# A recurrent layer on one core: TensorE's loop over four steps in place of eight, with x's products in two arms of a branch

## The edit

TensorE's program no longer follows the other engines' turns. A function of four steps (`half_turn`) is written out once for the first four steps, once in a loop, and once for the last four. The loop has an outer counter `n` of 63 turns and an inner one, `later`, of two passes; after each step's H products a branch on `later`, and inside it one on `n`, picks the x products of that gap. The loop's head is put on the first slot of a block of instructions. The other engines keep their turns. The x parts of turns 0 and 1 beyond the first two are made in 384 columns in the banks a to d during the first four steps, copied to the new tile `x_first`, and put into the gates' banks from there, as the later ones are from `x_parts`. Two loads of x move forward in their queue.

```diff
+        x_first = sb("x_first", [P, 6, COLS])
...
+            sp.dma_start(x_plain[:, 0, 2:4], x_t[0][:, 2:4]).then_inc(x_second_loaded, 16)
             for g in range(3):
                 sp.dma_start(wh[g][:], w_h[g]).then_inc(wh_loaded[g], 16)
-            sp.dma_start(x_plain[:, 0, 2:4], x_t[0][:, 2:4]).then_inc(x_rest_loaded, 16)
+            sp.dma_start(x_plain[:, 1], x_t[1]).then_inc(x_rest_loaded, 16)
...
+            def plain_to(q, to):
+                plain(q, lambda rows, lo, hi: to[rows, lo:hi], 0, COLS).then_inc(plain_done, 1)
...
-            def turn(n, ends=True, begins=True):
...
-                for s8 in range(8):
...
+            def half_turn(i, t, x_gap, first=False, end=False):
+                for c in range(4):
                     par, s = divmod(c, 2)
...
+                    recur(R, t + c, c)
+                    if first and c == 0:
+                        plain_to(2, a_bank)
+                    if s == 0 and not first:
                         pe.wait_ge(v_put[par], i)
+                    recur(Z, t + c, c)
...
+                    recur(H, t + c, c)
+                    x_gap(c)
...
+            def plain_gap(c):
+                if c == 0:
+                    pe.wait_ge(x_rest_loaded, 16)
+                elif c >= 2:
+                    pe.wait_ge(bank_ready, c - 1)
+                plain_to(4 + c, (c_bank, d_bank, a_bank, b_bank)[c])
+
+            def batch_begins(c, n):
+                if c == 0:
+                    pe.wait_ge(a_started, n + 1)
+                    pe.wait_ge(x_loaded, 16 * (n + 1))
+                    pe.wait_ge(w_sub_made, 3)
+                    x_products(a_bank, 1, FIRST).then_inc(p1a_done, 1)
...
+            def batch_goes_on(c, n):
+                if c == 0:
+                    pe.wait_ge(z22a_out, n + 1)
+                    x_products(a_bank, 4, FIRST).then_inc(p4a_done, 1)
+                    pe.wait_ge(b_put_d, n + 1)
+                    pe.wait_ge(w_sub3_made, 5)
+                    x_products(d_bank, 6, SECOND).then_inc(p6d_done, 1)
...
+            def batch_gap(c, n, later):
+                with pe.If(later):
+                    with pe.If_lt(pe.to_reg(n), turns - 2):
+                        batch_goes_on(c, n)
+                with pe.Else():
+                    if c == 0:
+                        with pe.If(n):
+                            batch_ends(n)
+                    with pe.If_lt(pe.to_reg(n), turns - 2):
+                        batch_begins(c, n)
...
-            turn_loop(pe, turn)
+            half_turn(0, 0, plain_gap, first=True)
+            with nc.Fori(0, turns - 1, engines=[mybir.EngineType.PE], head_slot={mybir.EngineType.PE: 0}) as n:
+                with pe.Fori(0, 2) as later:
+                    half_turn(2 * n + 1 + later, 8 * n + 4 + 4 * later, lambda c: batch_gap(c, n, later))
+            half_turn(2 * turns - 1, 8 * turns - 4, lambda c: None, end=True)
             project_y(1).then_inc(y_projected, 1)
...
+                if isinstance(n, int) and n < 2:
+                    act.wait_ge(plain_out, 4 * n + p - 1)
+                    return x_first[:, 4 * n + p - 2]
...
+            def keep_plain(q):
+                act.wait_ge(plain_done, q - 1)
+                of = (c_bank, d_bank, a_bank, b_bank)[q % 4]
+                nc.scalar.copy(x_first[:, q - 2], of[:, 0:COLS]).then_inc(plain_out, 1)
```

More of the change, by code:

```diff
@@ L120, in gru @@
         x_first_loaded = sem("x_first_loaded")
+        x_second_loaded = sem("x_second_loaded")
         x_rest_loaded = sem("x_rest_loaded")
@@ L137, in gru @@
         plain_done = sem("plain_done")
+        plain_out = sem("plain_out")
+        bank_ready = sem("bank_ready")
         u_put = [sem("u_put0"), sem("u_put1")]
@@ L253, in _ @@
             load_res(1, 1)
-            sp.wait_ge(x_rest_loaded, 16)
-            sp.dma_start(x_plain[:, 1], x_t[1]).then_inc(x_rest_loaded, 16)
             turn_loop(sp, turn)
@@ L522, in x_products, with plain, plain_to_gates @@
                 return mm
-            def plain(q, cols, ms):
+            def plain(q, to, cols, width):
                 n, p = divmod(q, 4)
                 row, i = divmod(p, 2)
-                par = q % 2
-                for m in ms:
+                for m in range(G):
                     k, j = divmod(m, 2)
                     x = x_plain[:, n, X_RAW[row, k]].rearrange("p (i j q) -> p i j q", i=2, j=2)[:, i, j]
-                    w = w_all[:, 4 + W_RAW[k, cols]].rearrange("p (j t c) -> p j t c", j=2, t=G)[:, j]
+                    w = [w_all[:, 4 + W_RAW[k, l]].rearrange("p (j t c) -> p j t c", j=2, t=G)[:, j] for l in range(2)]
                     for t in range(G):
                         rows = slice(Q * t, Q * (t + 1))
[L535 to L542, removed]
-                return mm
+                        for l in range(2):
+                            lo, hi = max(cols, HALF * l), min(cols + width, HALF * (l + 1))
+                            if lo < hi:
+                                mm = nc.tensor.matmul(to(rows, lo, hi), x, w[l][:, t, lo - HALF * l:hi - HALF * l],
+                                                      start=False, stop=(m == G - 1), skip_group_check=True)
+                return mm
+            def plain_to_gates(q):
+                par = q % 2
+                plain(q, lambda rows, lo, hi: u_bank[par][rows, lo:hi], 0, RH)
+                plain(q, lambda rows, lo, hi: v_bank[rows, P * par + lo - RH:P * par + hi - RH], RH, P)
+            def plain_to(q, to):
+                plain(q, lambda rows, lo, hi: to[rows, lo:hi], 0, COLS).then_inc(plain_done, 1)
             def y_product(at, of, w):
@@ L616, in recur @@
                 mm.then_inc(pre_done[g], 1)
[L618 to L640, removed]
@@ L642, in turn @@
-            def turn(n, ends=True, begins=True):
[L643 to L646, removed]
-                for s8 in range(8):
-                    odd, c = divmod(s8, 4)
-                    i, t = 2 * n + odd, 8 * n + s8
-                    par, s = divmod(c, 2)
[L651 to L658, removed]
+            def half_turn(i, t, x_gap, first=False, end=False):
+                for c in range(4):
+                    par, s = divmod(c, 2)
+                    if s == 0 and not (first and par == 0):
+                        if first:
+                            pass
+                        else:
+                            pe.wait_ge(u_put[par], i)
+                    recur(R, t + c, c)
+                    if first and c == 0:
+                        plain_to(2, a_bank)
+                    if s == 0 and not first:
@@ L659, in turn @@
                         pe.wait_ge(v_put[par], i)
-                    if s == 0 and static and 1 <= q < 7:
-                        pe.wait_ge(v_put[1 - par], (q + 1) // 2)
-                    recur(Z, t, c)
+                    recur(Z, t + c, c)
+                    if first and c == 0:
+                        plain_to(3, b_bank)
                     if c == 0:
@@ L677, in turn @@
                         q2()
[L678 to L738, removed]
-                        x_products(d_bank, 1, SECOND).then_inc(p1d_done, 1)
@@ L751, in turn @@
                         project_y(0).then_inc(y_projected, 1)
+            def plain_gap(c):
[10 more added lines that the diff above has]
+                    x_products(a_bank, 1, FIRST).then_inc(p1a_done, 1)
+                elif c == 1:
+                    pe.wait_ge(b_put_a, n + 1)
+                    pe.wait_ge(s_ready[2], n + 1)
+                    pe.wait_ge(w_sub_made, 9)
+                    x_products(a_bank, 6, FIRST).then_inc(p6a_done, 1)
+                    x_products(b_bank, 2, FIRST).then_inc(p2a_done, 1)
+                elif c == 2:
+                    pe.wait_ge(c_put_a, n + 1)
+                    pe.wait_ge(s_ready[3], n + 1)
+                    pe.wait_ge(s_ready[4], n + 1)
+                    pe.wait_ge(w_sub_made, 15)
+                    x_products(a_bank, 7, FIRST).then_inc(p7a_done, 1)
+                    x_products(c_bank, 3, FIRST, (0, 1))
+                else:
+                    x_products(c_bank, 3, FIRST, (2,)).then_inc(p3a_done, 1)
+                    pe.wait_ge(b_started_a, n + 1)
+                    pe.wait_ge(w_sub_made, 18)
+                    x_products(b_bank, 5, FIRST).then_inc(p5a_done, 1)
+                    pe.wait_ge(d_started, n + 1)
+                    pe.wait_ge(x_sub_made, 4 * n + 4)
+                    pe.wait_ge(w_sub3_made, 1)
+                    x_products(d_bank, 1, SECOND).then_inc(p1d_done, 1)
@@ new lines, in batch_goes_on @@
+            def batch_goes_on(c, n):
[5 more added lines that the diff above has]
+                    x_products(d_bank, 6, SECOND).then_inc(p6d_done, 1)
+                elif c == 1:
+                    x_products(b_bank, 2, SECOND).then_inc(p2d_done, 1)
+                    pe.wait_ge(c_put_d, n + 1)
+                    x_products(d_bank, 7, SECOND, (0,))
```

(54 more changed lines are left out.)

## What the kernel has to compute

```python
Xz = einsum('btc,hc->tbh', X, Wxz) + bxz      # Xr, Xh likewise
def step(H, xs):
    xz, xr, xh = xs
    Z = sigmoid(xz + H @ Whz.T + bhz)
    R = sigmoid(xr + H @ Whr.T + bhr)
    H_tilda = tanh(xh + R * H @ Whh.T + bhh)
    H_new = Z * H + (1.0 - Z) * H_tilda
    return H_new, H_new @ Whq.T + bhq
_, Ys = scan(step, h0, (Xz, Xr, Xh))
out = x + transpose(Ys, (1, 0, 2))
```

## Baseline

| | before |
|---|---|
| time, median of 3 | 3005.53 us |
| the profiled execution: time, span | 2997.05 us, 2995.2 us |
| granted clock of TensorE, mean | 0.933 |
| TensorE matmuls, busy | 88656, 2366.8 us (79%) |
| VectorE, ScalarE, GpSimd, busy | 1587.1, 1224.5, 887.7 us |
| chain that ended last | TensorE 77%, issue 21%, VectorE 1%, DMA 1% |

### Profiler output for the unedited kernel

The page is one execution under the profiler, slowest core; times in us unless marked ns, Lnnn a source line. Parts: engine busy times, 40 slices in busy tenths (PEclk is TensorE's granted clock), DMA queues, the critical chain, the costliest instruction groups (busy, mean ns, idle before and its releaser), DMA issues.

```text
span 2995.2 us, 204121 instructions
## 1 busy us (share of the span) xinstructions
PE 2366.8 (79%) x88656; PEld 2161.6 (72%) x88656; DVE 1587.1 (53%) x9106; ACT 1224.5 (41%) x5986; POOL 887.7 (30%) x1830
## 2 busy tenths in 40 slices
PE   8877878777787877877778778787777877778787
PEld 6767767677676776777767777777776777767777
DVE  6555545454554554555545455455555545545556
ACT  3444434343343433434334343343433434334443
POOL 3223223232332322323223232332322323233231
PEclk9999999999999999999999999999999999999999
DMA  3000000000000000000000000000000000000000
GB/s 122 19 22 20 24 17 24 22 20 24 17 24 22 20 24 17 24 22 20 24 17 24 24 19 24 18 23 24 19 24 17 24 22 20 24 17 24 22 22 20
DMA packets 85079, 71.40 MB, mean 24 GB/s; under 512 B 9490, under 2 KB 75410, under 8 KB 83474
## 3 DMA queue, kind: packets, MB, share of 16 engines
q1 hardware_dynamic: 84240, 57.81, 6.4%
q10 hardware_dynamic: 4, 0.02, 0.0%
HBM read 41.01 MB, written 16.78 MB: 19 GB/s over the span
## 4 chain that ended last, share of the span: by engine, by line
PE 77%; issue 21%; DVE 1%; DMA 1%; ACT 0%; SPq 0%; DVEq 0%
PE u_bank L613 35%; PE v_bank L613 17%; PE y_bank L548 7%; PE d_bank L520 5%; PE b_bank L520 5%; PE a_bank L520 5%; PE c_bank L520 3%; DMA wh<-in_w_hh 1%; DVE w_sub L1026 0%; PE u_bank L536 0%; PE v_bank L541 0%; DVE scanned L1073 0%; DVE pre_t L971 0%; DVE wq_sums L1011 0%; ACT scan_on L959 0%
## 5 line engine op out<-in xcount | busy, mean ns | idle before, releaser
L613 PE MATMUL u_bank<-wh,scanned 128*16 128x128 f32 (+1 forms) x16384 | 683.8, 287 | 439.6 <-issue 430.1
L971 DVE STREAM_TRANSPOSE pre_t<-u_bank 128x32 f32<-128x32 f32 (+1 forms) x3072 | 455.7, 200 | 916.7 <-PE u_bank L613 891.5
L613 PEld LDWEIGHTS u_bank<-wh,scanned 128*16 128x16 f32 (+1 forms) x16384 | 474.7, 106 | 518.9 <-issue 500.7
L613 PE MATMUL v_bank<-wh,scanned 128*16 128x128 f32 (+1 forms) x16384 | 683.9, 290 | 41.5 <-issue 37.6
L613 PE MATMUL u_bank<-wh,reset_state 128*16 128x128 f32 (+1 forms) x16384 | 653.1, 282 | 43.3 <-issue 39.2
L613 PEld LDWEIGHTS v_bank<-wh,scanned 128*16 128x16 f32 (+1 forms) x16384 | 540.2, 110 | 89.2 <-issue 69.9
L314 POOL TENSOR_TENSOR x_parts<-z_of 128x96 f32<-128x96 f32 x744 | 340.6, 458 | 693.0 <-DVE h_sums L991 301.6
L613 PEld LDWEIGHTS u_bank<-wh,reset_state 128*16 128x16 f32 (+1 forms) x16384 | 482.1, 107 | 77.7 <-issue 64.7
L936 ACT ACTIVATE r_gate<-pre_t 128x16 f32<-128x16 f32 (+1 forms) x1536 | 234.9, 216 | 709.2 <-DVE pre_t L971 705.4
L314 POOL TENSOR_TENSOR z_of<-z_of 128x96 f32<-128x96 f32 x558 | 255.8, 458 | 791.6 <-DVE reset_state L1124 645.4
L959 ACT ACTIVATE scan_on<-pre_t 128x16 f32<-128x16 f32 (+1 forms) x1536 | 238.0, 219 | 453.7 <-DVE pre_t L971 453.7
(11 more groups left out here) (129 smaller groups left out, 3249.5 us busy)
## 6 DMA issues: line engine op xcount, KB each, us to landing
y_io<-in_x_res SPq DMA_DIRECT2D x256, 64.0 KB, 2.4
out<-y_io SPq DMA_DIRECT2D x256, 64.0 KB, 1.6
x_all<-in_x_t SPq DMA_DIRECT2D x62, 256.0 KB, 2.8
w_all<-in_w_x SPq DMA_DIRECT2D x2, 1536.0 KB, 8.1
wh<-in_w_hr SPq DMA_DIRECT2D x1, 1024.0 KB, 12.5
wh<-in_w_hz SPq DMA_DIRECT2D x1, 1024.0 KB, 14.4
wh<-in_w_hh SPq DMA_DIRECT2D x1, 1024.0 KB, 16.5
wq<-in_w_q SPq DMA_DIRECT2D x1, 1024.0 KB, 6.2
```

Source lines behind the costliest of these rows:

```text
L613: mm = nc.tensor.matmul(gate_rows(g, par, slice(Q * j, Q * j + rows)), of, wh[g][:, m, P * j:P * (j + 1)], start=False, stop=(m == G - 1), ...
L971: nc.vector.transpose(flat(pre_t[g][:, a:b]), gate_part(g, par, a, b)).then_inc(done, 1)
```

## Measured

New time over old: 1.0388, so slower.

| | before | after |
|---|---|---|
| time, median of 8 | 3007.0 us | 3124.95 us (3118.5 to 3129.79) |
| ratio, 95% interval | | 1.0388, 1.0373 to 1.0403 |
| the profiled execution: time, span | 2997.05 us, 2995.2 us | 3122.34 us, 3120.5 us |
| granted clock of TensorE, mean | 0.933 | 0.924 |
| TensorE matmuls, busy | 88656, 2366.8 us | 88464, 2369.2 us |

The account below looks back on a forecast made before the run. The prediction took TensorE's instruction stream to bound the kernel: 2995 us less 630 us of waits is 2365, about 100 us less for clock and overlap, about 60 us back for branches and waits, 2320 us, range 2130 to 2920.

Parts of the forecast that it names:

- The kernel is bound by the reads of TensorE's instructions: TensorE's loop: it is read anew every turn, and some 630 us of the 2995.2 us span are waits.
- The changed loop has about 7.5 blocks, and a loop of that size either stays or does not: TensorE's loop: 888 of 1384 matmuls, about 7.5 blocks in place of 12; if it stays, reads and stalls end.
- The Trainium skill's statement of 128 KiB: TensorE's instruction store: the skill gives 128 KiB, eight blocks, but also says only two lines are kept; no row decides.
- If the reads end, 2320 us: Whole kernel: 2995 less 630 us of waits is 2365, about 100 us less, about 60 back; faster 0.77.
- the clock and the overlap of matmuls: TensorE's loop: clock recovers from 0.93 and matmuls no longer drained at each stall overlap, about 100 us less.
- branches and waits that come to light: Branches in every step, and waits for ScalarE and VectorE that show once stalls end, give back about 60 us.
- If the loop does not stay, about 4350 us: TensorE's loop: 7.5 blocks at about 3.75 us and a 5.9 us return, 34 us per half turn, 126 times; slower 0.21.
- The clock recovers: TensorE in a loop turn: the clock of 0.93 should recover with the stalls gone, within the 100 us less.
- The first turns change by a few us only: The turns ahead of the loop: the change moves their time by only a few us.

## Review

### Why the prediction was wrong

The prediction was 2320 us, in a range of 2130 to 2920 us, with 0.21 for slower. The kernel took 3124.95 us.

**The main cause.** TensorE's instructions are read over a DMA queue in blocks of 16 KB, 256 instructions each, and the changed loop is 1824 instructions long, seven blocks and 32 instructions more. With the loop cut to 1776 instructions, inside seven blocks, by leaving out three of the 49 block products, the kernel made 21 reads of instructions and took 2203.78 us; the same instructions moved by 32 slots, so that they touch an eighth block, made 588 reads and took 3120.39 us. The changed kernel has those 588 reads too, 21 for the program and 63 times nine: eight blocks of code and one more. They come between one turn and the next, 62 times, and once inside the last turn. So in every turn between the first and the last one of the two passes over the four steps (the later) finds the code in place and takes 16.0 us, and the other (the earlier) has to read it and takes 32.2 us. Before, a turn of 46.7 us was read in 12 blocks; now it takes 48.2 us. Three reads fewer per turn saved nothing, because the nine fall into one pass, with half of the turn's work, and none runs beside the matmuls of the other.

Point by point:

- *The kernel is bound by the reads of TensorE's instructions.* Right. With hardly any reads in the loop and all but 31 us of the work, the kernel fell from 3000.6 to 2203.78 us, with TensorE busy for 96% of the span.
- *The changed loop has about 7.5 blocks, and a loop of that size either stays or does not.* This is the step that failed. The prediction set 7.5 blocks against a possible eight (the compiled loop has 7.1) and left out the ninth read, which the counts show and which is taken to be of the block past the loop's end; and it had only the two pure cases, all reads gone or all of them paid twice per turn. Between them lies the case that came: a loop that is held from one pass to the next and lost at the end of that one. With the loop of 1776 instructions and an arm of 48 more that is never taken, which made both passes read, the kernel took 4052.41 us, without the arm 2203.78 us; their mean is 3128 us, and the changed kernel took 3124.95 us. That the two agree so closely is in part luck, since both of those runs leave out 31 us of products.
- *The Trainium skill's statement of 128 KiB.* "Runtime: NRT & Kernel Launch", section "Instruction fetch mechanics", gives TensorE 128 KiB and refills of 16 KiB, which is eight blocks. The runs agree: eight blocks of code stay through a whole pass, with nine none do (ten reads in each of 125 passes). The same section's statement that only two lines are kept doesn't agree with them for TensorE.
- *If the reads end, 2320 us.* The mechanism was right and one term too small: 2203.78 us, or about 2235 us with the 31 us of the products left out. For the clock and the overlap of matmuls the prediction took off about 100 us, without a working; TensorE's busy time fell from 2366.8 to 2110.4 us, some 225 us beyond those products. For branches and waits that come to light it gave back 60 us; TensorE was idle for 91.5 us of the span of 2201.9 us. The branches hid behind the matmuls but for some 0.8 us where the outer loop returns, 48.7 us in all, and waits for VectorE's scan were 10.6 us.
- *If the loop does not stay, about 4350 us.* Close: 4052.41 us with nine reads per pass and 4492.48 us with ten.
- *The clock recovers.* In the pass without reads it does: the granted clock is 1.00, the upper level of 2.4 GHz, and it is 0.999 over the whole run with the loop inside seven blocks. In the other pass of the changed kernel it is 0.89: after 5.04 us idle it is 0.50 for the next 3.4 us, the lower level of 1.2 GHz, and the first 32 matmuls take 1.91 us in place of 0.87 us.
- *The first turns change by a few us only.* Too low: the changed kernel is 10 us behind at the first step's scan and 11 us by step 12. The prediction had no term for the last two turns, which take 26 us longer; there passes that skip x's products still read the blocks that hold them, and the last turn is read in both its passes. No run shows either of these alone.

**What stays open.** Which pass loses the head isn't settled. With the nested loops, and with a single counter, it is the later pass, which jumps over the x products of the earlier one into the eighth block; with an arm that is never taken put at the end of the earlier pass, both; with eight output products moved behind the branch, so that both passes run straight into the eighth block, the earlier one (3195.37 us). What holds in all of them, but for the second pass of that last run, is that a pass that found its code in place ended with the extra read, and that a pass that had read its code ended without one, unless it jumped into the loop's last block. That the extra read is the block past the end is inferred from the counts, nine reads for eight blocks and ten for nine, and from its place: in the changed kernel two reads start 0.7 us apart where the later pass ends, and seven follow. The trace doesn't name the block.

### What to carry to other kernels

Look for waits of TensorE that nothing releases, evenly spaced, beside reads on the instruction queue: then code length is a cost like any other, and a loop of at most seven blocks of 256 instructions, with its head on the first slot of a block, removed it here. Leave a block free for the extra read, and count the compiled instructions with both arms of every branch, since skipped code is read too. Shortening this loop by a third brought nothing, and the next 48 instructions all of it.

### What the runs showed of the hardware

- TensorE's store of instructions keeps a loop's code across its return: 1776 instructions, seven blocks, ran 126 passes with 21 reads in the whole program, while the loop of 2768 matmuls and loads that the kernel had before was read in each turn, 12 blocks. It holds eight blocks of 16 KB by what the runs show: a pass over 1824 instructions, which touch eight, ran without a read, and with nine every pass was read.
- A store that is one block too small for a loop doesn't lose one block but all: nine reads for eight blocks, ten for nine. That each block read takes the place of the one needed next would explain this; it is inferred.
- In a pass that is read the reads come 3.2 to 5.1 us apart, one after another, behind the two that start 0.7 us apart where the pass before it ends, while TensorE needs 16.0 us for the half turn of about 1400 instructions that they feed: these small float32 matmuls use up instructions faster than they are read.
- Branches and register arithmetic inside code that is in place cost next to nothing: in the later pass TensorE was busy 15.99 of 16.00 us. The inner return into code that is in place left a wait of 0.24 us.
